# Shallower block buffers in the attention sums, and an earlier store in the plain convolution, of a four-layer graph network

## The chip, the cores and the metric

The kernel runs on one core of a Trainium2 chip. A core has a matrix engine (PE), a vector engine (DVE), a scalar engine (ACT), a general engine (POOL) and SyncE (SP), which here mostly issues DMA transfers. Every engine works through its own instructions in order and they synchronise through semaphores. The metric is the device time of one execution in microseconds (us); lower is better.

## The reference

The program is a graph network of four layers over 6250 nodes and 100,000 edges. Each node has 64 scalars and 32 three-vectors, so a row is 160 numbers wide. Layers 0 and 2 weigh each edge's value with a softmax over the edges that end in the same node (with 8 heads in layer 0 and 4 in layer 2) and add them up per node. Layers 1 and 3 form a product of gathered node rows, edge directions and edge weights and add it up per node. After each layer comes a residual and a layer norm. The parts that matter here are the weighted sum at the end of layer 0 (layer 2 has the same form), and the sum of layer 3:

```
a  = a / (segment_sum(a, edge_dst, num_segments=n)[edge_dst] + 1e-12)
ns = segment_sum(vs * a[..., None], edge_dst, num_segments=n)
nv = segment_sum(vv * a[..., None, None], edge_dst, num_segments=n)
...
w = silu(edge_scalars @ fcW1 / sqrt(RAD)) @ fcW2 / sqrt(HID)
xs, xv = f_s[edge_src], f_v[edge_src]
outA, outD = wA * xs * y0, wD * einsum('eud,ed->eu', xv, y1) / sqrt(3)
outB, outC = wB * xs * y1, wC * xv * y0
agg = segment_sum(concatenate([outA, outD, outB, outC]), edge_dst, num_segments=n)
```

## The kernel before

Edges are padded to 128 x 784 and sorted by destination. A block is four tiles of 128 edges (TM = 4), so there are NM = 196 blocks. A per-node sum is made by windows of 128 nodes: DVE compares each edge's key with the lane number, which gives a one-hot matrix `hot`, and PE multiplies it with the edge rows. Where a block holds edges of two windows it is visited twice, which makes V = 244 visits; `total` carries the running sum over visits (kept or zeroed by `keep`), and every visit's total is stored to the table `sums`. Node phases read `sums` afterwards.

The program runs its stages one after another with a barrier between them. The change touches two functions, which make three of the stages: `attention_sums` (once for layer 0, once for layer 2) and `plain_convolution` (layer 3). In both, the helper `steps` gives each engine one body per step. In step n the body handles visit n - skew for each of its parts, written `i_of(skew)`; a visit's buffer is u = i % RING. The steps in the middle are a hardware loop that is RING bodies long, with a branch at its end.

**attention_sums.** SP waits until visit i - RING has been weighted by DVE (`weighted_s`) and POOL (`weighted_v`), reads the block number from on-chip memory (`value_load`, line 1327), and issues three loads: the values (320 KB, line 1328), the keys (line 1329) and the softmax weights (line 1330). POOL waits for the three, shifts the keys (line 1344), makes three products (line 1348) and a copy (line 1350); that copy raises `weighted_v`. DVE makes one product (line 1364), the one-hot matrix (line 1367) and the total of the visit before (line 1374). PE does the four accumulating products (line 1392). ACT issues the store (line 1403). `val`, `pb`, `key` and `total` have RING = 4 buffers; `rel`, `hot`, `wv` and the two PSUM banks have two.

**plain_convolution.** The loop is deeper: TURN (skew 0), PRE (1), WEIGHTS (2), PRODUCT (3), SUM (4), TOTAL (5), STORE (6), with RING = 4. In a step SP first loads the edge rows of visit i (line 1582), after waits for `products` and `rel` of visit i - 4, then issues the store of visit i - 6 (line 1586), after a wait for its total. PE in a step works in this order: transpose of the loaded rows of visit i (line 1620, TURN), sum of visit i - 4 (line 1627), first weight product of i - 1 (line 1634), second weight product of i - 2 (line 1641). POOL gathers the source rows of visit i with four indirect transfers (line 1603). DVE in a step makes the products of visit i - 3 (lines 1684 to 1699; 1699 raises `products`), the one-hot matrix (line 1701), and then the total of visit i - 5 (line 1708).

Of the kernel before, what the change touches and what calls it, by code (L numbers as in the profile page):

```python
# [15 lines left out]
F32 = mybir.dt.float32  # L16
# [5 lines left out]
P = 128  # L22
# [1277 lines left out]
def attention_sums(nc, W, D, layer, H, tag):  # L1300
# [3 lines left out]
    with ExitStack() as ctx:  # L1304
        S = Names(nc, ctx, tag)
        sem = S.sem
        ring = lambda name, shape, n, dt=F32: [S.sb(f"{name}{u}", shape, dt) for u in range(n)]
# [10 lines left out]
        @block.sync  # L1318
        def _(sp):
            sp.dma_start(sums[0], W["zeros"][:, 0:width]).then_inc(sem("first"), 16)  # L1320

            def body(i_of):
                if m := i_of(0):
                    i, u, j = m
                    wait_apart(sp, sem("weighted_s"), i - RING + 1, sem("sp_passed"))
                    wait_apart(sp, sem("weighted_v"), i - RING + 1, sem("sp_passed"))
                    at = sp.value_load(W["block"][0:1, bass.ds(i, 1)], min_val=0, max_val=NM - 1)
                    sp.dma_start(val[u][:, :, :].rearrange("p t c -> p (t c)"), block_at(values, at)).then_inc(sem(f"in{u}"), 16)
                    sp.dma_start(key[u][:, :], block_at(targets, at)).then_inc(sem(f"in{u}"), 16)
                    sp.dma_start(pb[u][:, :, :].rearrange("p t h -> p (t h)"), block_at(weights, at)).then_inc(sem(f"in{u}"), 16)  # L1330

            steps(sp, V, LAST, body, RING)
            sp.wait_ge(sem("first"), 16)

        @block.gpsimd
        def _(pool):
            tt = nc.gpsimd.tensor_tensor

            def body(i_of):
                if m := i_of(0):  # L1340
                    i, u, j = m
                    wait_apart(pool, sem(f"in{u}"), (j + 1) * 48, sem("pool_passed"))
                    wait_apart(pool, sem("hot"), i - 1, sem("pool_passed"))
                    tt(rel[u % 2][:, :], key[u][:, :], W["shift"][:, bass.ds(i, 1)].to_broadcast([P, TM]), ALU.add).then_inc(sem("rel"), 1)
                    wait_apart(pool, sem("summed"), i - 1, sem("pool_passed"))
                    for d in range(3):
                        a = C0 + C1 * d
                        tt(wv[u % 2][:, :, a:a + C1].rearrange("p t (h c) -> p t h c", h=H),  # L1348
                           val[u][:, :, a:a + C1].rearrange("p t (h c) -> p t h c", h=H), bcast(pb[u][:, :, :], 3, HV), ALU.mult)
                    nc.gpsimd.tensor_copy(wv[u % 2][:, :, CX:width], pb[u][:, :, :]).then_inc(sem("weighted_v"), 1)  # L1350

            steps(pool, V, LAST, body, RING)

        @block.vector
        def _(dve):
            tt = nc.vector.tensor_tensor
            nc.vector.memset(total[RING - 1][:, :], 0.0).then_inc(sem("empty"), 1)

            def body(i_of):
                if m := i_of(0):  # L1360
                    i, u, j = m
                    dve.wait_ge(sem(f"in{u}"), (j + 1) * 48)
                    wait(dve, sem("summed"), i - 1)
                    tt(wv[u % 2][:, :, 0:C0].rearrange("p t (h c) -> p t h c", h=H), val[u][:, :, 0:C0].rearrange("p t (h c) -> p t h c", h=H),
                       bcast(pb[u][:, :, :], 3, HS), ALU.mult).then_inc(sem("weighted_s"), 1)
                    dve.wait_ge(sem("rel"), i + 1)
                    tt(hot[u % 2][:, :, :], bcast(W["lane"][:, :], 1, TM), bcast(rel[u % 2][:, :], 2, P), ALU.is_equal).then_inc(sem("hot"), 1)
                if m := i_of(1):
# [9 lines left out]
            steps(dve, V, LAST, body, RING)  # L1378

        @block.tensor  # L1380
        def _(pe):
            passed = sem("pe_passed")

            def body(i_of):
                if m := i_of(0):
# [5 lines left out]
                    for k in range(TM):  # L1391
                        last = nc.tensor.matmul(psS[u % 2][:, 0:width], hot[u % 2][:, k, :], wv[u % 2][:, k, :], start=(k == 0), stop=(k == TM - 1))  # L1392
                    last.then_inc(sem("summed"), 1)

            steps(pe, V, LAST, body, RING)

        @block.scalar
        def _(act):
# [5 lines left out]

            steps(act, V, LAST, body, RING)
            for u in range(RING):
                act.wait_ge(sem(f"stored{u}"), 16 * (V // RING))

# [1268 lines left out]
```

## Time and profile before

| | us |
|---|---|
| median of three runs | 12904.99 |
| lowest and highest of them | 12904.59, 12920.82 |
| the profiled execution's own time | 12904.59 |
| its span | 12902.5 |

| engine | busy us in the span | share |
|---|---|---|
| PE | 9885.7 | 77% |
| DVE | 8807.8 | 68% |
| POOL | 8182.8 | 63% |
| ACT | 4719.2 | 37% |

No engine is full over the whole span, since the stages have different limits. In time, attention_sums of layer 0 lies at 2980 to 3609 us, that of layer 2 at 10146 to 10756 us, and plain_convolution at 11016 to 12560 us. In the views below, "SPq" marks an instruction of SP's queue; in a timeline each row has its start, its duration, engine, line, operation, what it writes and reads, and in brackets how long the engine sat idle before it and what ended that. Times are from the start of the span.

### The profile page before, as it was taken

What the parts mean: (1) busy time and instruction counts of PE and PEld (TensorE: products, weight loads), DVE (VectorE), ACT (ScalarE), POOL (GpSimd) and SP (SyncE); (2) the same over time, 40 slices, a digit from 0 to 9 for tenths busy, and PEclk for the clock granted to TensorE, in tenths of its full rate; (3) what the DMA queues carried; (4) which work ended last, traced back from release to release, by engine and by line L of the source; (5) the groups of instructions that cost most, each with busy time, mean ns of one, the idle gap of its engine ahead of it and who ended that gap; (6) DMA issues with size and microseconds to landing.
All of it is one profiled execution on the core that took longest, in us unless ns stands there. A gap on an engine that the chain in (4) does not pass through costs nothing. (4 is left out here: it accounts for less than half of the span.)

```text
span 12902.5 us, 240346 instructions
## 1 busy us (share of the span) xinstructions
PE 9885.7 (77%) x54203; PEld 7990.2 (62%) x54203; DVE 8807.8 (68%) x21902; ACT 4719.2 (37%) x11245; POOL 8182.8 (63%) x8692
## 2 busy tenths in 40 slices
PE   2999999954555666666655699999999465899985
PEld 2888888854454322222224599999999354556654
DVE  4677777777643555555554599999999765667763
ACT  1455555530022222222212377777777001333331
POOL 4788888845733888888870366666665483566660
PEclk7788888877965777777775699999999786899995
DMA  3454545425610788888884222222222463233331
GB/s 90 107 114 115 114 114 115 114 69 138 169 46 19 128 131 132 131 131 131 131 136 146 71 76 74 73 75 75 74 74 66 105 170 82 77 87 88 90 88 44
DMA packets 1339117, 1294.03 MB, mean 100 GB/s; under 512 B 504078, under 2 KB 1142018, under 8 KB 1338374
## 3 DMA queue, kind: packets, MB, share of 16 engines
q0 software_dynamic: 347904, 594.12, 25.0%
q1 hardware_dynamic: 913612, 653.03, 18.9%
q10 hardware_dynamic: 77498, 45.68, 1.2%
q8 instruction: 44, 0.72, 0.0%
q14 instruction: 59, 0.48, 0.0%
HBM read 781.38 MB, written 510.73 MB: 100 GB/s over the span
## 5 line engine op out<-in xcount | busy, mean ns | idle before, releaser
L625 POOL DMA_INDIRECT e_gs<-tab_src,e_ix x1568 | 1730.4, 1104 | 933.8 <-DMA e_ix<-in_dst 515.7
L625 POOL DMA_INDIRECT e_gd<-tab_dst,e_ix x1568 | 1617.7, 1032 | 478.0 <-issue 478.0
L676 PE MATMUL e_psS<-e_rows,e_same 128*128 128x480 f32 x1568 | 1121.6, 882 | 862.6 <-DVE e_same L650 862.6
L694 POOL DMA_INDIRECT acc<-e_sums,e_row x784 | 1250.6, 1595 | 239.1 <-issue 200.0
L676 PEld LDWEIGHTS e_psS<-e_rows,e_same 128*128 128x128 f32 x1568 | 433.8, 294 | 1556.6 <-issue 1529.2
L581 PE MATMUL e_psF<-w_ident,e_F 128*128 128x128 f32 x7056 | 1339.6, 303 | 12.7 <-ACT e_FT L602 6.1
L608 ACT ACTIVATE e_O<-e_psO 128x352 f32<-128x352 f32 (+1 forms) x2352 | 1049.9, 446 | 763.5 <-PE e_psO L594 738.3
L1603 POOL DMA_INDIRECT e_g<-tab_src,e_er x976 | 968.6, 992 | 513.5 <-issue 286.3
L1392 PE MATMUL s_psS<-s_wv,s_hot 128*128 128x168 f32 (+1 forms) x3904 | 785.9, 355 | 628.6 <-POOL s_wv L1350 251.8
L602 ACT ACTIVATE e_FT<-e_psF 128x384 f32<-128x384 f32 x2352 | 1147.0, 488 | 308.9 <-PE e_psF L581 273.9
L1392 PEld LDWEIGHTS s_psS<-s_wv,s_hot 128*128 128x128 f32 x3904 | 677.1, 223 | 736.9 <-issue 545.7
L684 ACT ACTIVATE e_sums<-e_psS 128x480 f32<-128x480 f32 x784 | 447.8, 571 | 1526.7 <-PE e_psS L676 1526.7
L581 PEld LDWEIGHTS e_psF<-w_ident,e_F 128*128 128x128 f32 x7056 | 936.6, 162 | 108.7 <-issue 58.6
L625 POOL DMA_INDIRECT e_g<-tab_src,e_ix x784 | 824.2, 1051 | 248.7 <-issue 179.8
L2138 POOL TENSOR_TENSOR n_st<-n_st,w_half 128x8 f32<-128x8 f32 x70 | 113.5, 1638 | 1098.9 <-DVE n_st L2563 951.9
L1348 POOL TENSOR_TENSOR s_wv<-s_val,s_pb 128x128 f32<-128x128 f32 x1464 | 778.3, 558 | 29.4 <-PE s_psS L1392 28.1
L1627 PE MATMUL e_psS<-e_rows,e_hot 128*128 128x384 f32 x1952 | 766.2, 541 | 38.8 <-issue 36.7
L593 PE MATMUL e_psO<-w_l_t,e_FT 128*128 128x128 f32 x3136 | 726.8, 318 | 0.0
L1515 DVE TENSOR_TENSOR e_prod<-e_g,e_dirs 128x384 f32<-128x384 f32 x196 | 109.5, 559 | 881.7 <-DMA e_g<-tab_src,e_ix 881.7
L591 PE MATMUL e_psO<-w_l_t,e_FT 96*128 96x128 f32 x3136 | 686.4, 304 | 2.5 <-ACT e_O L608 1.7
L592 PE MATMUL e_psO<-w_l_x,e_FT 128*128 128x96 f32 x3136 | 630.6, 286 | 0.0
L594 PE MATMUL e_psO<-w_l_t,e_FT 96*128 96x96 f32 x3136 | 623.8, 284 | 0.0
(481 smaller groups left out, 25759.3 us busy)
## 6 DMA issues: line engine op xcount, KB each, us to landing
s_val<-val SPq DMA_DIRECT2D x488, 320.0 KB
val<-e_O SPq DMA_DIRECT2D x392, 320.0 KB, 2.6
acc<-w_zeros SPq DMA_DIRECT2D x392, 139.5 KB
n_ag<-acc SPq DMA_DIRECT2D x56, 960.0 KB
e_krow<-in_src_t SPq DMA_DIRECT2D x196, 256.0 KB
sums<-e_total SPq DMA_DIRECT2D x244, 192.0 KB
e_es<-in_es SPq DMA_DIRECT2D x196, 130.0 KB
e_gs<-tab_src,e_ix POOLq DMA_INDIRECT x1568
```

What stands on the lines that cost most here:

```text
L581: last = nc.tensor.transpose(psF[:, P * g:P * g + P], F[:, k, P * g:P * g + P], ident[:, :])
L591: nc.tensor.matmul(o[:, 0:scalars], f[0:96, 0:P], W[w + "_t0"][:, :], start=True, stop=True, skip_group_check=True)
L593: nc.tensor.matmul(o[:, x0:x0 + P], f[:, P:2 * P], W[w + "_t1"][:, :], start=False, stop=True, skip_group_check=True)
L602: nc.scalar.activation(FT[:, k, :], psF[:, 0:F_W], ACT.Copy).then_inc(S.sem(tag + "_FT"), 1)
L608: nc.scalar.activation(O[:, k, :], o[:, 0:width], ACT.Copy).then_inc(S.sem(tag + "_O"), 1)
L625: pool.indirect_dma_start(into[t][u][:, k, :], None, tables[t], bass.IndirectOffsetOnAxis(ix[u][:, t, k:k + 1], 0))\
L676: nc.tensor.matmul(psS[(k) % len(psS)], T["same"][u][:, k, :], values[:, k, :], start=True, stop=True)\
L694: pool.indirect_dma_start(acc[k], bass.IndirectOffsetOnAxis(T["row"][u][:, k:k + 1], 0), T["sums"][u][:, k, :], None, compute_op=ALU.add). ...
L1348: tt(wv[u % 2][:, :, a:a + C1].rearrange("p t (h c) -> p t h c", h=H), val[u][:, :, a:a + C1].rearrange("p t (h c) -> p t h c", h=H), bcas ...
L1392: last = nc.tensor.matmul(psS[u % 2][:, 0:width], hot[u % 2][:, k, :], wv[u % 2][:, k, :], start=(k == 0), stop=(k == TM - 1))
L1603: pool.indirect_dma_start(g[u][:, k, :], None, D["tab_src"], bass.IndirectOffsetOnAxis(er[u][:, k, 12:13].bitcast(I32), 0))\
L1627: last = nc.tensor.matmul(psS[u % 2][:, 0:width], hot[u % 2][:, k, :], rows[u % 2][:, k, :], start=(k == 0), stop=(k == TM - 1))
```

## The change

In attention_sums the ring goes from four buffers to two: `val`, `pb`, `key` and `total` lose half of their buffers, SP waits for visit i - 2 to be weighted before it loads visit i, and the loops of all five engines are two bodies long. In plain_convolution the step STORE is gone, and the store of a visit is issued in the step of its total, one step earlier (visit i - 5 beside the load of visit i). The rest of the program is the same. Its core:

```diff
-        RING = 4
-        val, pb, key = ring("val", [P, TM, CX], RING), ring("pb", [P, TM, H], RING), ring("key", [P, TM], RING, I32)
-        rel, hot, wv = ring("rel", [P, TM], 2, I32), ring("hot", [P, TM, P], 2), ring("wv", [P, TM, width], 2)
-        total = ring("total", [P, width], RING)
+        pair = lambda name, shape, dt=F32: [S.sb(f"{name}{u}", shape, dt) for u in range(2)]
+        val, pb, key = pair("val", [P, TM, CX]), pair("pb", [P, TM, H]), pair("key", [P, TM], I32)
+        rel, hot, wv = pair("rel", [P, TM], I32), pair("hot", [P, TM, P]), pair("wv", [P, TM, width])
+        total = pair("total", [P, width])
...
-                    wait_apart(sp, sem("weighted_s"), i - RING + 1, sem("sp_passed"))
-                    wait_apart(sp, sem("weighted_v"), i - RING + 1, sem("sp_passed"))
+                    wait_apart(sp, sem("weighted_s"), i - 1, sem("sp_passed"))
+                    wait_apart(sp, sem("weighted_v"), i - 1, sem("sp_passed"))
...
-            steps(sp, V, LAST, body, RING)
+            steps(sp, V, LAST, body)
...
-                    nc.vector.scalar_tensor_tensor(out=total[u][:, :], in0=total[(u - 1) % RING][:, :], scalar=W["keep"][:, bass.ds(i, 1)],
-                                                   in1=psS[u % 2][:, 0:width], op0=ALU.mult, op1=ALU.add).then_inc(sem("totals"), 1)
+                    nc.vector.scalar_tensor_tensor(out=total[u][:, :], in0=total[1 - u][:, :], scalar=W["keep"][:, bass.ds(i, 1)],
+                                                   in1=psS[u][:, 0:width], op0=ALU.mult, op1=ALU.add).then_inc(sem("totals"), 1)
...
-    TURN, PRE, WEIGHTS, PRODUCT, SUM, TOTAL, STORE = 0, 1, 2, 3, 4, 5, 6
-    LAST, RING = STORE, 4
+    TURN, PRE, WEIGHTS, PRODUCT, SUM, TOTAL = 0, 1, 2, 3, 4, 5
+    LAST, RING = TOTAL, 4
...
-                if m := i_of(STORE):
+                if m := i_of(TOTAL):
                     i, u, j = m
                     wait_apart(sp, sem("totals"), i + 1, sem("sp_passed"))
```

On SP, at the start of attention_sums of layer 0, the queue before the change holds this; the digit behind `s0_val`, `s0_key` and `s0_pb` is the buffer.

```order
L1328 DMA s0_val3<-val 128x640
L1329 ISA
L1329 DMA s0_key3<-dst_sorted 128x4
L1330 ISA
L1330 DMA s0_pb3<-probs_8 128x32
L106 UNCONDITIONAL_BRANCH
L106 ISA
L1327 ISA
L1327 TENSOR_LOAD w_block
L1327 ISA x2
L1328 ISA
L1328 DMA s0_val0<-val 128x640
```

After the change the same place on SP (where the lines are one lower) holds this:

```order
L1327 DMA s0_val1<-val 128x640
L1328 ISA
L1328 DMA s0_key1<-dst_sorted 128x4
L1329 ISA
L1329 DMA s0_pb1<-probs_8 128x32
L1326 TENSOR_LOAD w_block
L1326 ISA x2
L1327 ISA
L1327 DMA s0_val0<-val 128x640
```

The first buffer is used again after the second load, not after the fourth; the instructions of one visit are the same.

On SP, at the first store of plain_convolution, before the change (`e3_er` are the loaded edge rows, `sums3<-e3_total0` is the store of visit 0):

```order
L1582 DMA e3_er1<-edge_rows 128x64
L1581 TENSOR_LOAD w_block
L1581 ISA x2
L1582 ISA
L1582 DMA e3_er2<-edge_rows 128x64
L1586 DMA sums3<-e3_total0 128x384
```

and after it:

```order
L1581 DMA e3_er1<-edge_rows 128x64
L1585 DMA sums3<-e3_total0 128x384
L1580 TENSOR_LOAD w_block
L1580 ISA x2
L1581 ISA
L1581 DMA e3_er2<-edge_rows 128x64
```

The store of visit 0, and the wait for its total, now stand ahead of the load of visit 6 (the second use of `e3_er2`) instead of behind it, and so for every visit after. PE, DVE, ACT and POOL keep their order in this stage.

## Rows read from the trace of the kernel before

**Rows 1.** Windows of attention_sums (layer 0) and plain_convolution; columns named in the first line.
```profile
core 0: us, PE busy (x) PEld busy (x) DVE busy (x) ACT busy (x) POOL busy (x), PEclk, DMA share, GB/s
2980.00:3609.00 629.00, 390.66 (x1952) 333.63 (x1952) 406.38 (x732) 0.00 (x0) 487.50 (x1220) 0.89 0.63 168
...
11016.00:12560.00 1544.00, 1429.60 (x6100) 930.17 (x6100) 1085.37 (x2440) 510.01 (x1465) 1025.68 (x1220) 0.94 0.33 88
```

**Rows 2.** Line 1328, block loads: attention_sums of layer 0, then of layer 2 (ns min/median/max).
```profile
L1328 SPq DMA_DIRECT2D s_val<-val x244: 333/338/354, 2980.5 to 3599.8; - x122
...
L1328 SPq DMA_DIRECT2D s_val<-val x244: 332/333/355, 10146.2 to 10748.1; - x122
```

**Rows 3.** Timeline, layer 0 first block: start us, us, engine, line [idle before <-releaser].
```profile
2980.49 0.35 SPq L1328 DMA_DIRECT2D s_val<-val  x1
...
2981.57 0.33 SPq L1330 DMA_DIRECT2D s_pb<-probs  x1
...
2983.82 0.19 POOL L1344 TENSOR_TENSOR s_rel<-s_key,w_shift 128x4 int32<-128x4 int32 x1 [206.46 <-DMA s_pb<-probs]
```

**Rows 4.** Timeline, layer 0 in its loop: three blocks of SP and POOL.
```profile
3303.16 0.34 SPq L1328 DMA_DIRECT2D s_val<-val  x1
...
3304.19 0.33 SPq L1330 DMA_DIRECT2D s_pb<-probs  x1
...
3304.60 0.20 POOL L1344 TENSOR_TENSOR s_rel<-s_key,w_shift 128x4 int32<-128x4 int32 x1 [0.50 <-DMA s_pb<-probs]
...
3305.99 0.34 SPq L1328 DMA_DIRECT2D s_val<-val  x1
3306.30 0.21 POOL L1350 COPY s_wv<-s_pb 128x32 f32<-128x32 f32 x1
...
3306.97 0.20 POOL L1344 TENSOR_TENSOR s_rel<-s_key,w_shift 128x4 int32<-128x4 int32 x1 [0.46 <-DMA s_pb<-probs]
3307.03 0.33 SPq L1330 DMA_DIRECT2D s_pb<-probs  x1
...
3310.02 0.20 POOL L1344 TENSOR_TENSOR s_rel<-s_key,w_shift 128x4 int32<-128x4 int32 x1 [1.15 <-DMA s_pb<-probs]
```

**Rows 5.** Groups by line, POOL in attention_sums of layer 0: xcount | busy, mean ns | idle.
```profile
L1348 POOL TENSOR_TENSOR s_wv<-s_val,s_pb 128x128 f32<-128x128 f32 x732 | 393.0, 564 | 10.9 <-PE s_psS L1392 10.8
L1350 POOL COPY s_wv<-s_pb 128x32 f32<-128x32 f32 x244 | 64.6, 265 | 0.0
L1344 POOL TENSOR_TENSOR s_rel<-s_key,w_shift 128x4 int32<-128x4 int32 x244 | 54.6, 224 | 329.8 <-DMA s_pb<-probs 316.4 <-issue 7.1 <-PE s_psS L1392 5.1
```

**Rows 6.** Line 1708, totals of plain_convolution, first and last start.
```profile
L1708 DVE SCALAR_TENSOR_TENSOR e_total<-e_total,w_keep,e_psS x244: 598/604/614, 11043.9 to 12559.4; 128x384 f32<-128x384 f32 x122
```

**Rows 7.** Line 1582, block loads of plain_convolution: who waited for them.
```profile
  PE e_psE L1620: 77.2, 106
```

**Rows 8.** Timeline, plain_convolution in its loop: SP, DVE and PE.
```profile
11800.32 0.34 SPq L1582 DMA_DIRECT2D e_er<-edge_rows  x1
...
11802.32 0.27 PE L1620 MATMUL e_psE<-w_ident,e_er 128*64 128x128 f32 x1 [0.40 <-DMA e_er<-edge_rows]
...
11804.52 0.28 DVE L1699 TENSOR_TENSOR e_rows<-e_psW,e_dot 128x128 f32<-128x128 f32 x1
...
11805.33 0.60 DVE L1708 SCALAR_TENSOR_TENSOR e_total<-e_total,w_keep,e_psS 128x384 f32<-128x384 f32 x1
...
11805.77 0.33 SPq L1582 DMA_DIRECT2D e_er<-edge_rows  x1
...
11806.43 0.35 SPq L1586 DMA_DIRECT2D sums<-e_total  x1
...
11806.78 1.56 PE L1641 MATMUL e_psW<-w_l_fc,e_h 64*128 64x192 f32 x8
...
11810.95 0.28 DVE L1699 TENSOR_TENSOR e_rows<-e_psW,e_dot 128x128 f32<-128x128 f32 x1
```

**Rows 9.** Window of plain_convolution at a high granted clock.
```profile
11800.00:12000.00 200.00, 183.25 (x821) 120.75 (x819) 146.92 (x331) 68.76 (x198) 136.84 (x165) 0.98 0.34 92
```

More of the change, by code:

```diff
@@ L1306, in attention_sums @@
         sem = S.sem
-        ring = lambda name, shape, n, dt=F32: [S.sb(f"{name}{u}", shape, dt) for u in range(n)]
-        RING = 4
-        val, pb, key = ring("val", [P, TM, CX], RING), ring("pb", [P, TM, H], RING), ring("key", [P, TM], RING, I32)
-        rel, hot, wv = ring("rel", [P, TM], 2, I32), ring("hot", [P, TM, P], 2), ring("wv", [P, TM, width], 2)
-        total = ring("total", [P, width], RING)
+        pair = lambda name, shape, dt=F32: [S.sb(f"{name}{u}", shape, dt) for u in range(2)]
+        val, pb, key = pair("val", [P, TM, CX]), pair("pb", [P, TM, H]), pair("key", [P, TM], I32)
+        rel, hot, wv = pair("rel", [P, TM], I32), pair("hot", [P, TM, P]), pair("wv", [P, TM, width])
+        total = pair("total", [P, width])
         psS = [S.ps(f"psS{u}", [P, 512]) for u in range(2)]
@@ L1343, in body @@
                     wait_apart(pool, sem("hot"), i - 1, sem("pool_passed"))
-                    tt(rel[u % 2][:, :], key[u][:, :], W["shift"][:, bass.ds(i, 1)].to_broadcast([P, TM]), ALU.add).then_inc(sem("rel"), 1)
+                    tt(rel[u][:, :], key[u][:, :], W["shift"][:, bass.ds(i, 1)].to_broadcast([P, TM]), ALU.add).then_inc(sem("rel"), 1)
                     wait_apart(pool, sem("summed"), i - 1, sem("pool_passed"))
@@ L1347, in body @@
                         a = C0 + C1 * d
-                        tt(wv[u % 2][:, :, a:a + C1].rearrange("p t (h c) -> p t h c", h=H),
+                        tt(wv[u][:, :, a:a + C1].rearrange("p t (h c) -> p t h c", h=H),
                            val[u][:, :, a:a + C1].rearrange("p t (h c) -> p t h c", h=H), bcast(pb[u][:, :, :], 3, HV), ALU.mult)
-                    nc.gpsimd.tensor_copy(wv[u % 2][:, :, CX:width], pb[u][:, :, :]).then_inc(sem("weighted_v"), 1)
-            steps(pool, V, LAST, body, RING)
+                    nc.gpsimd.tensor_copy(wv[u][:, :, CX:width], pb[u][:, :, :]).then_inc(sem("weighted_v"), 1)
+            steps(pool, V, LAST, body)
         @block.vector
@@ L1356, in _ @@
             tt = nc.vector.tensor_tensor
-            nc.vector.memset(total[RING - 1][:, :], 0.0).then_inc(sem("empty"), 1)
+            nc.vector.memset(total[1][:, :], 0.0).then_inc(sem("empty"), 1)
             def body(i_of):
@@ L1363, in body @@
                     wait(dve, sem("summed"), i - 1)
-                    tt(wv[u % 2][:, :, 0:C0].rearrange("p t (h c) -> p t h c", h=H), val[u][:, :, 0:C0].rearrange("p t (h c) -> p t h c", h=H),
+                    tt(wv[u][:, :, 0:C0].rearrange("p t (h c) -> p t h c", h=H), val[u][:, :, 0:C0].rearrange("p t (h c) -> p t h c", h=H),
                        bcast(pb[u][:, :, :], 3, HS), ALU.mult).then_inc(sem("weighted_s"), 1)
                     dve.wait_ge(sem("rel"), i + 1)
-                    tt(hot[u % 2][:, :, :], bcast(W["lane"][:, :], 1, TM), bcast(rel[u % 2][:, :], 2, P), ALU.is_equal).then_inc(sem("hot"), 1)
+                    tt(hot[u][:, :, :], bcast(W["lane"][:, :], 1, TM), bcast(rel[u][:, :], 2, P), ALU.is_equal).then_inc(sem("hot"), 1)
                 if m := i_of(1):
@@ L1373, in body @@
                     dve.sem_inc(sem("dve_passed"), 1)
-                    nc.vector.scalar_tensor_tensor(out=total[u][:, :], in0=total[(u - 1) % RING][:, :], scalar=W["keep"][:, bass.ds(i, 1)],
-                                                   in1=psS[u % 2][:, 0:width], op0=ALU.mult, op1=ALU.add).then_inc(sem("totals"), 1)
+                    nc.vector.scalar_tensor_tensor(out=total[u][:, :], in0=total[1 - u][:, :], scalar=W["keep"][:, bass.ds(i, 1)],
+                                                   in1=psS[u][:, 0:width], op0=ALU.mult, op1=ALU.add).then_inc(sem("totals"), 1)
             dve.wait_ge(sem("empty"), 1)
-            steps(dve, V, LAST, body, RING)
+            steps(dve, V, LAST, body)
         @block.tensor
@@ L1391, in body @@
                     for k in range(TM):
-                        last = nc.tensor.matmul(psS[u % 2][:, 0:width], hot[u % 2][:, k, :], wv[u % 2][:, k, :], start=(k == 0), stop=(k == TM - 1))
+                        last = nc.tensor.matmul(psS[u][:, 0:width], hot[u][:, k, :], wv[u][:, k, :], start=(k == 0), stop=(k == TM - 1))
                     last.then_inc(sem("summed"), 1)
-            steps(pe, V, LAST, body, RING)
+            steps(pe, V, LAST, body)
         @block.scalar
@@ L1403, in body @@
                     act.dma_start(sums[bass.ds(i + 1, 1), :, :].rearrange("o p c -> (o p) c"), total[u][:, :]).then_inc(sem(f"stored{u}"), 16)
-            steps(act, V, LAST, body, RING)
-            for u in range(RING):
-                act.wait_ge(sem(f"stored{u}"), 16 * (V // RING))
+            steps(act, V, LAST, body)
+            for u in range(2):
+                act.wait_ge(sem(f"stored{u}"), 16 * (V // 2))
 def cross_convolution(nc, W, D, gather_by, sum_by, tag):
```

## The prediction

> **What bounds the kernel now.** I read the windows first, to see whether an engine is full in the three stages that the change touches. In attention_sums of layer 0, 629 us hold 487.5 us of POOL, 406.4 of DVE and 390.7 of PE, and the DMA engines are busy 0.63 of the time [rows 1]: nothing is full. plain_convolution is another case: PE is busy 1429.6 of 1544 us there [rows 1], so it is nearly full. All else in the program is untouched.
>
> Then the pace. SP's first and last load of attention_sums lie 619.3 us apart in layer 0 and 601.9 in layer 2 [rows 2]; by 243 steps that is 2.55 and 2.48 us a visit. The timeline says what sets it. Call k the visit that POOL starts at 3304.60. Visit k+1 has its weights issued at 3304.19 and starts on POOL at 3306.97; visit k+2 has its values issued at 3305.99, its weights at 3307.03, and starts at 3310.02. Before each start POOL sat idle for that transfer (0.50, 0.46 and 1.15 us) [rows 4]. So a visit is loaded about one visit ahead of its use, though four buffers would let SP run three ahead. SP is not held by a buffer; it is its own pace that is the limit: 1.03 us from values to weights, 2.83 us from one visit's values to the next (a step with the loop's branch in it) [rows 4]. POOL's own work is (393.0 + 64.6 + 54.6) / 244 = 2.10 us a visit [rows 5], under the pace of 2.55.
>
> In plain_convolution the totals run from 11043.9 to 12559.4 us [rows 6], 6.24 us a visit. At a granted clock of 0.98, 821 PE instructions pass in 200 us [rows 9], and a visit has 6100 / 244 = 25 of them [rows 1], so 6.09 us a visit. PE waited 106 times, 77.2 us in all, for SP's load [rows 7]: its first instruction of a step is the transpose of what was just loaded, and everything else of PE's step stands behind it.
>
> **Part one: two buffers in attention_sums.** No instruction of a visit goes or comes; a wait tightens. With two buffers the load of k+2 needs POOL's copy of k. That copy ends at 3306.30 + 0.21 = 3306.51, and the load was issued at 3305.99 [rows 4], before that. So the wait binds at once, and a loop through SP, DMA and POOL closes over two visits. Its terms:
> - End of the copy to the issue of the values. No row of this stage shows SP woken by a wait. plain_convolution has the same sequence (two waits, the block number, the issue): products end at 11804.52 + 0.28 = 11804.80, the load is issued at 11805.77 [rows 8]: 0.97 us.
> - Values to weights: 1.03 us [rows 4].
> - Weights issued to POOL's start: 2.25 us for the first visit, with little else in flight and no loop registers [rows 3]; 2.78 and 2.99 us in the loop, where SP's next values transfer overlaps it [rows 4]. After the change the next transfer is further off, but the loop's registers stay. I take 2.6.
> - POOL's start to the copy's end: 3304.60 to 3306.51, 1.91 us [rows 4], against a mean of 2.10 [rows 5]. I take 2.0.
>
> Sum 6.60 us for two visits, 3.30 for one. SP's own 2.83 and POOL's 2.10 fit inside, and so does the branch, which SP passes while it would wait. That is 0.75 us more in layer 0 and 0.82 in layer 2, by 243: 183 + 200 = 383 us. The bounds: (0.97 + 1.03 + 2.25 + 1.91) / 2 = 3.08 us, which gives 129 + 147 = 276; and (0.97 + 1.03 + 2.99 + 2.10) / 2 = 3.55, which gives 243 + 259 = 502. Fewer buffers for `total` cost nothing: a store has two visits, 6.6 us, to land.
>
> The Trainium skill, DMA: Bandwidth & Descriptors, section Anatomy of one DMA, splits the time of one transfer into a fixed 2.0 us and its bytes by 436 GB/s; for the values that would be an estimate of 2.75 us from their issue. The trace has 2983.82 - 2980.49 = 3.33 us from that issue to POOL's start, with two more transfers between [rows 3], so it does not agree. By the page the loop would be (0.97 + 2.75 + 2.0) / 2 = 2.86 us and this part only about 170 us.
>
> **Part two: the store one step earlier in plain_convolution.** In a step DVE ends the products (11804.80), then the one-hot matrix, then the total of visit i - 5 (11805.33 + 0.60 = 11805.93, so 1.13 us later) [rows 8]. Before, SP issues the next load 0.97 us after the products, and the store behind it finds its total done. Now the store stands ahead of that load in SP's order, and its total is the one that DVE only just makes. Queued behind the waiting store is the next load, and behind that PE's transpose and POOL's gathers. New path from the products' end to the load: 1.13 to the total; from there to the store's issue I take 11806.43 - 11805.77 - 0.33 = 0.33 us, the gap between load and store today; 0.35 for the store's issue; 0.97 for the load's own sequence [all rows 8]. Sum 2.78 us, 1.81 later than now.
>
> What that costs depends on a loop over two visits: products' end, load, transpose, the rest of PE's step up to the last weight product, products again. Load to transpose 11800.32 to 11802.32, 2.00 us; transpose to the end of the weight products 11802.32 to 11806.78 + 1.56 = 11808.34, 6.02 us; from there to the products' end 11810.95 + 0.28 = 11811.23, 2.89 us [rows 8]. Today: 0.97 + 2.00 + 6.02 + 2.89 = 11.88, 5.94 a visit, just below the 6.09 that is seen, so there is next to no slack. After: 13.69, 6.85 a visit at full clock. Today's mean is 6.24 against 6.09 at clock 0.98; when PE has slack in its step some of that 0.15 is absorbed, and I add 0.10: 6.95. That is 0.71 more, by 243: 173 us. Bounds: a store that issues right at its total and a landing with 0.3 us of PE's restart saved give 6.6 (88 us); 7.2 (233 us) if slow-clock steps count in full and landings lengthen by 0.5. POOL's gathers start later by the same 1.81 us, but feed products three steps on, which hides them. Draining one step less at the end saves under 10 us once.
>
> **Sum.** 12904.6 (the profiled execution, 0.4 below the median of 12905.0) + 383 + 173 = 13,461; I say 13,460.
>
> **Rivals.**
> - The store's new place costs nothing, because PE, busy 93% of its stage, hides it. Only part one pays: 13,288. For it: PE is nearly full. Against: PE already waits in 106 of 244 steps for that load [rows 7].
> - PE's clock falls in plain_convolution, as PE now idles more. It is granted 0.94 there, and 0.89 in attention_sums where PE is busy 62% [rows 1]. Between 0.98 and 0.94 a visit grows by 0.15 us; a fall to 0.80 would be 0.53 more on 243, so 13,590. With a fall only to 0.89 it is 46 us, inside my range. The Trainium skill, TensorE: Matmul & The Clock Gate, section What's actually happening, says "the default state is throttled, and activity releases the throttle"; by that rule the two windows agree in direction.
> - Two buffers suffice. In this kernel that would mean that SP's pace of 2.55 stays the longest, and only part two pays: 13,078. It needs a loop under 5.1 us, so 1.1 us from the weights' issue to POOL against the least seen, 2.25 [rows 3]. With it goes the case that neither wait binds, about 12,905. The Trainium skill, Trainium Kernel Development and Optimization, section Best Practices, has two buffers as the remedy ("Double-buffer for performance"), which would be this rival.
> - Faster: neither wait binds, and plain_convolution, with its earlier store, runs at its loop of 5.94 instead of 6.24, which is 73 us less, 12,832. It decides whether a load waits for a total at all; the order of queue and timeline speaks against it.
>
> **How the numbers follow.** Forecast 0.70; store hidden 0.10; clock falls far 0.10; two buffers suffice, part two pays 0.05; no change 0.03; faster 0.02. A measurement of this kernel can tell about 0.2%, 26 us, from no change. So faster 0.02, within 0.03, slower 0.95. The bounds of the two parts added give 12904.6 + 364 = 13,269 to 12904.6 + 735 = 13,640; both at the same end is unlikely, so the range is 13,290 to 13,605, which takes in most of the second rival and the edge of the first.
>
> **What would show it.** In attention_sums: visits 3.1 to 3.5 us apart; SP's values about 1 us after POOL's copy; POOL idle above 1 us before each start; a lower DMA share than 0.63. In plain_convolution: the store ahead of the load, the load some 2.8 us after the products; PE waiting for the load in nearly every step, about 1 us; visits 6.8 to 7.1 apart. I am wrong if POOL's waits do not grow, if weights land in under 2.2 us, or if the granted clock of plain_convolution falls below 0.88.

## The result and the profile after

The changed kernel takes 13,738.9 us in the median of four runs (13,729.6 to 13,761.2), against 12,912.9 us for the kernel before in the same session: 1.064 times as long, 95% interval 1.062 to 1.066. The forecast was 13,460 us with a range up to 13,605. Direction and place were right, the size was not: 826 us slower, where 555 were forecast.

The three windows below are those of attention_sums (layer 0, then layer 2) and plain_convolution in the changed kernel; columns are as in [rows 1].

```profile
2979.00:3804.00 825.00, 590.65 (x1952) 500.25 (x1952) 410.26 (x731) 0.00 (x0) 464.93 (x1220) 0.56 0.49 128
10334.00:11158.00 824.00, 592.35 (x1952) 503.49 (x1952) 408.54 (x732) 0.00 (x0) 457.68 (x1220) 0.54 0.49 125
11414.00:13388.00 1974.00, 1618.03 (x6100) 1011.29 (x6100) 1084.87 (x2441) 509.56 (x1465) 1004.72 (x1220) 0.82 0.25 69
```

Attention sums have the same 1952 PE instructions, in 825 us instead of 629. No engine is full: POOL's busy share falls from 78% to 56% and DVE's from 65% to 50%. PE's rises from 62% to 72% for the same instructions, as its granted clock is 0.56 there, where [rows 1] has 0.89. plain_convolution has its same 6100, in 1974 us instead of 1544, and its granted clock is 0.82, where [rows 1] has 0.94. The first and last starts of the loads of the two attention stages and of the totals give the pace, as in [rows 2] and [rows 6]:

```profile
L1327 SPq DMA_DIRECT2D s_val<-val x244: 332/339/355, 2979.7 to 3795.0; - x122
```

```profile
L1327 SPq DMA_DIRECT2D s_val<-val x244: 332/337/357, 10334.7 to 11148.6; - x122
```

```profile
L1707 DVE SCALAR_TENSOR_TENSOR e_total<-e_total,w_keep,e_psS x244: 599/604/615, 11442.4 to 13387.7; 128x384 f32<-128x384 f32 x122
```

The view of who waited for the plain convolution's loads has, where [rows 7] had 77.2 us in 106 waits:

```profile
  PE e_psE L1619: 338.9, 122
```

| stage | us a visit before | forecast | after | cost, 243 visits |
|---|---|---|---|---|
| attention_sums, layer 0 | 2.55 | 3.30 | 815.3 / 243 = 3.36 | 196 |
| attention_sums, layer 2 | 2.48 | 3.30 | 813.9 / 243 = 3.35 | 212 |
| plain_convolution | 6.24 | 6.95 | 1945.3 / 243 = 8.01 | 430 |

The three sum to 838 us; the spans differ by 13,735.7 - 12,902.5 = 833. So, to some 5 us, nothing was lost or won elsewhere. The attention part is within 7% of its forecast of 383 us (408). The plain convolution cost 430 us where 173 were forecast: the miss is there.

In attention_sums of layer 0 the loop can be read off as forecast. These are POOL and SP in the timeline (start, duration, queue or engine, line, and in brackets the idle time before):

```profile
3303.35 0.21 POOL L1349 COPY s_wv<-s_pb 128x32 f32<-128x32 f32 x1
...
3304.58 0.34 SPq L1327 DMA_DIRECT2D s_val<-val  x1
...
3305.64 0.33 SPq L1329 DMA_DIRECT2D s_pb<-probs  x1
...
3308.59 0.20 POOL L1343 TENSOR_TENSOR s_rel<-s_key,w_shift 128x4 int32<-128x4 int32 x1 [1.60 <-DMA s_pb<-probs]
...
3310.28 0.21 POOL L1349 COPY s_wv<-s_pb 128x32 f32<-128x32 f32 x1
```

Copy ends 3303.56, values issued 3304.58 (1.02 us later; 0.97 taken), weights 3305.64 (1.06; 1.03), POOL starts on that visit at 3308.59 (2.95; 2.6), copy ends 3310.49 (1.90; 2.0): 6.93 us over two visits in this instance, 6.71 in the mean of the stage. POOL sat idle 1.60 us for the transfer. Over the whole stage it waited for nothing else (the first 208 us of this idle time lie before the stage's first visit):

```profile
L1343 POOL TENSOR_TENSOR s_rel<-s_key,w_shift 128x4 int32<-128x4 int32 x244 | 49.1, 201 | 560.8 <-DMA s_pb<-probs 560.8
```

The plain convolution shows what the forecast did not have:

```profile
12200.89 0.28 DVE L1698 TENSOR_TENSOR e_rows<-e_psW,e_dot 128x128 f32<-128x128 f32 x1
...
12201.69 0.60 DVE L1707 SCALAR_TENSOR_TENSOR e_total<-e_total,w_keep,e_psS 128x384 f32<-128x384 f32 x1
...
12202.03 1.56 PE L1640 MATMUL e_psW<-w_l_fc,e_h 64*128 64x192 f32 x8
...
12202.53 0.36 SPq L1585 DMA_DIRECT2D sums<-e_total  x1
...
12204.40 0.35 SPq L1581 DMA_DIRECT2D e_er<-edge_rows  x1
...
12206.57 0.39 PE L1619 MATMUL e_psE<-w_ident,e_er 128*64 128x128 f32 x1 [2.98 <-DMA e_er<-edge_rows]
...
12207.23 4.87 PE L1626 MATMUL e_psS<-e_rows,e_hot 128*128 128x384 f32 x8 [0.27 <-DVE e_hot L1700]
...
12207.84 0.36 SPq L1585 DMA_DIRECT2D sums<-e_total  x1
...
12209.35 0.33 SPq L1581 DMA_DIRECT2D e_er<-edge_rows  x1
...
12213.04 1.56 PE L1640 MATMUL e_psW<-w_l_fc,e_h 64*128 64x192 f32 x8
...
12214.54 0.30 PE L1619 MATMUL e_psE<-w_ident,e_er 128*64 128x128 f32 x1
...
12214.67 2.75 PE L1626 MATMUL e_psS<-e_rows,e_hot 128*128 128x384 f32 x8
```

Products end at 12201.17 and the total at 12202.29. The store is issued at 12202.53, right after the total; the load comes 1.87 us behind the store, at 12204.40. PE finished its step at 12203.59 and stands 2.98 us before the transpose at 12206.57. Then the sum of eight instructions takes 4.87 us. The next step's transpose, at 12214.54, waits for nothing, and its sum takes 2.75. So PE's wait doesn't spread evenly: it comes in every other step (122 waits in 244 steps, 2.8 us each), and the sum that follows it runs for most of its length at the lower of the clock's two levels, 1.2 GHz instead of 2.4.

This is no accident of one step. Of the sums that the stage's timeline shows whole, the 118 behind a wait took 4.1 to 5.5 us, 5.0 in the mean, and the 124 without one 2.75 to 2.85.

The kernel before has the same pattern, weaker: behind 103 waits of 0.66 us in the mean, 47 sums took more than 3 us, and the mean of the 103 is 3.58.

### The profile page after: what moved, and what is told of

Same layout as the page of the kernel before. It is cut to its first block and busy times, and to the rows that moved or that the text cites. A ratio compares the mean times of both kernels' runs of the same rounds, so it can differ in the third digit from the quotient of the medians.

```text
span 13735.7 us, 242376 instructions
## 1 busy us (share of the span) xinstructions
PE 10467.3 (76%) x54203; PEld 8391.8 (61%) x54203; DVE 8817.4 (64%) x21902; ACT 4716.7 (34%) x11245; POOL 8106.9 (59%) x8692
## 5 line engine op out<-in xcount | busy, mean ns | idle before, releaser
L1391 PE MATMUL s_psS<-s_wv,s_hot 128*128 128x168 f32 (+1 forms) x3904 | 1183.0, 481 | 639.9 <-POOL s_wv L1349 357.8
L1602 POOL DMA_INDIRECT e_g<-tab_src,e_er x976 | 940.0, 963 | 963.6 <-DVE e_rows L1698 665.1
L1391 PEld LDWEIGHTS s_psS<-s_wv,s_hot 128*128 128x128 f32 x3904 | 1003.7, 316 | 818.6 <-issue 624.0
L1626 PE MATMUL e_psS<-e_rows,e_hot 128*128 128x384 f32 x1952 | 941.0, 641 | 21.9 <-DVE e_hot L1700 12.3
L1343 POOL TENSOR_TENSOR s_rel<-s_key,w_shift 128x4 int32<-128x4 int32 x488 | 98.0, 201 | 1142.1 <-DMA s_pb<-probs 1142.0
L2255 ACT ACTIVATE n_sT<-n_psA 64x512 f32<-64x512 f32 x70 | 41.4, 591 | 1962.2 <-PE n_psA L2151 1960.9
L1626 PEld LDWEIGHTS e_psS<-e_rows,e_hot 128*128 128x128 f32 x1952 | 471.8, 254 | 360.5 <-issue 251.7
```

Of the source, the lines that this page charges most:

```text
L1391: last = nc.tensor.matmul(psS[u][:, 0:width], hot[u][:, k, :], wv[u][:, k, :], start=(k == 0), stop=(k == TM - 1))
L1602: pool.indirect_dma_start(g[u][:, k, :], None, D["tab_src"], bass.IndirectOffsetOnAxis(er[u][:, k, 12:13].bitcast(I32), 0))\
```

## The experiments

Each is compared with the kernel before on the same chip. The theory: (1) in the attention sums a loop SP, DMA, POOL over two visits closes; (2) in the plain convolution the wait for the total stands ahead of the next load in SP's queue, PE's whole step stands behind that load, and the gap lowers PE's clock, which lengthens the loop again. The rivals are named with each.

**One part alone, e1 and e2.** e1 takes only the new `attention_sums`, e2 only the new `plain_convolution`.

> Only the two-buffer attention sums, with the plain convolution of the kernel before. Theory A, the two parts are independent: visits 3.35 us apart in both attention stages as in the changed kernel, plain convolution back at 6.24, so before + 408 us, ratio 1.032. Theory B, part of the plain convolution's loss comes from the attention change (another placement in memory, another state of the clock): plain convolution stays well above 6.24 us a visit and the sum is above 1.045.

> Only the earlier store in the plain convolution, with four buffers in the attention sums. Theory A: visits 8.0 us apart in that stage, the attention stages at 2.55 and 2.48, before + 430 us, ratio 1.033. Theory B, the parts act on each other: a ratio under 1.02.

Measured: e1 1.031 (1.029 to 1.032), 3.34 and 3.33 us a visit in the attention stages and 6.30 in the plain convolution; e2 1.033 (1.032 to 1.035), 8.01 us a visit there. The two excesses, 0.031 and 0.033, add up to the 0.064 of the whole change. Within these intervals the parts don't act on each other.

**Wait or buffers, e5 and e6.** Both keep four buffers and the loop of four visits of the kernel before, and alter only what SP waits for (e5 below; e6 has `i - 2`).

```diff
-                    wait_apart(sp, sem("weighted_s"), i - RING + 1, sem("sp_passed"))
-                    wait_apart(sp, sem("weighted_v"), i - RING + 1, sem("sp_passed"))
+                    wait_apart(sp, sem("weighted_s"), i - 1, sem("sp_passed"))
+                    wait_apart(sp, sem("weighted_v"), i - 1, sem("sp_passed"))
```

> The kernel before, with its four buffers and its four-visit loop in the attention sums, but SP waits as with two (visit i - 2 weighted). Theory A, only that wait closes the loop: 3.35 us a visit in both attention stages as with two buffers, before + 400 us, ratio 1.031. Theory B, the shorter hardware loop with its branch every two visits, or the reuse of the buffers, has a share: visits under 3.1 us.

> As the run before it, but SP waits for visit i - 3, the depth that three buffers would give. Theory A: the loop of 6.7 us is spread over three visits, 2.2 us each, under SP's own pace, so nothing changes: 2.55 and 2.48 us a visit, ratio 1.000 within 0.003. Theory B, each visit of depth lost costs alike: half of the loss, ratio 1.015.

Measured: e5 1.032 (1.029 to 1.036), e6 1.0015 (0.9997 to 1.0032). The loads of layer 0 in e5, and then in e6:

```profile
L1328 SPq DMA_DIRECT2D s_val<-val x244: 333/338/354, 2984.3 to 3793.1; - x122
```

```profile
L1328 SPq DMA_DIRECT2D s_val<-val x244: 332/338/354, 2984.5 to 3604.8; - x122
```

808.8 / 243 = 3.33 us a visit and 620.3 / 243 = 2.55. The wait alone makes the whole loss; the hardware loop's length and the number of buffers have no share. A depth of three hides the loop fully, since 6.7 us over three visits is 2.2, under the pace of 2.55. The cost of depth is a step, not a slope.

**What lands last, e7.** The changed kernel with the values issued behind keys and weights (the line of the values moves below the other two).

> The changed kernel, with the large values transfer of the attention sums issued after keys and weights instead of ahead of them. Theory A, the large transfer's landing is what POOL waits for (3.3 to 3.8 us from its own issue), so issuing it 1.03 us later lengthens the loop by up to 1 us for two visits: 3.6 to 3.85 us a visit, 13,740 plus 120 to 240 us. Theory B, the last issue of the three sets the time whichever it is, 2.7 us before POOL starts: 3.35 us a visit, no change.

Measured: 1.075 (1.071 to 1.078) against before, where the changed kernel has 1.064; 3.60 and 3.58 us a visit, by the trace 116 us more in the two stages. In its timeline POOL now waits for the values:

```profile
3302.77 0.34 SPq L1327 DMA_DIRECT2D s_key<-dst_sorted  x1
...
3303.83 0.33 SPq L1329 DMA_DIRECT2D s_val<-val  x1
...
3306.92 0.20 POOL L1343 TENSOR_TENSOR s_rel<-s_key,w_shift 128x4 int32<-128x4 int32 x1 [2.18 <-DMA s_val<-val]
```

From the values' issue to POOL's start 3.09 us, against the 2.25 to 2.99 that the small weights took as the last issue in [rows 3, 4]. With the large transfer first, part of its landing lies under the issue of the two small ones. The loop grows by 0.5 us for two visits, at the low end of what theory A allowed.

**What set the pace before: e15, e9, e13, e16.** The prediction's first step was that SP's own instructions set the 2.55 us. e15 reads the block number twice, which makes SP alone slower:

```diff
+                    at = sp.value_load(W["block"][0:1, bass.ds(i, 1)], min_val=0, max_val=NM - 1)
                     at = sp.value_load(W["block"][0:1, bass.ds(i, 1)], min_val=0, max_val=NM - 1)
```

> The kernel before, with the block number read twice by SP in each visit of the attention sums, which adds nothing but about 0.55 us of SP's own instructions. Theory A, SP's own pace set these stages: 3.05 to 3.1 us a visit instead of 2.55 and 2.48, before plus 250 to 290 us, ratio 1.020. Theory B, landings or bandwidth set them and SP has room: visits stay at 2.5, ratio 1.000.

Measured: 1.0255 (1.024 to 1.027). Its loads of layer 0:

```profile
L1329 SPq DMA_DIRECT2D s_val<-val x244: 332/333/358, 2981.1 to 3736.0; - x122
```

754.9 / 243 = 3.11 us a visit, 0.56 more than before; layer 2 has 3.05, 0.58 more. What SP gained in instructions, the stage gained in time: SP had no room. That settles the direction. Relieving SP was harder. e9 takes keys and weights from SP and gives them to ACT's queue:

```diff
-                    sp.dma_start(key[u][:, :], block_at(targets, at)).then_inc(sem(f"in{u}"), 16)
-                    sp.dma_start(pb[u][:, :, :].rearrange("p t h -> p (t h)"), block_at(weights, at)).then_inc(sem(f"in{u}"), 16)
...
             def body(i_of):
+                if m := i_of(0):
+                    i, u, j = m
+                    wait_apart(act, sem("weighted_s"), i - RING + 1, sem("act_passed"))
+                    wait_apart(act, sem("weighted_v"), i - RING + 1, sem("act_passed"))
+                    at = act.value_load(W["block"][0:1, bass.ds(i, 1)], min_val=0, max_val=NM - 1)
+                    act.dma_start(key[u][:, :], block_at(targets, at)).then_inc(sem(f"in{u}"), 16)
+                    act.dma_start(pb[u][:, :, :].rearrange("p t h -> p (t h)"), block_at(weights, at)).then_inc(sem(f"in{u}"), 16)
                 if m := i_of(1):
```

> The kernel before, with keys and weights of the attention sums loaded by ACT's queue instead of SP's; four buffers as before. Theory A, SP's own pace of about 2.5 us sets these stages: with 1.03 us less on SP, the pace falls to what POOL (2.1 us and its waits) or ACT's queue allows, 2.1 to 2.3 us a visit, before minus 100 to 200 us, ratio 0.985 to 0.992. Theory B, the landing of the transfers (or their bandwidth) sets it: 2.5 us a visit stays, ratio 1.000.

Measured: 1.152 (1.150 to 1.155), far outside both theories: 6.4 us a visit. The edit repeats the fault of the change's second part: ACT's load of visit i + 1 stands behind its store of visit i - 1, which waits for a total that DVE makes in the step of visit i, behind that visit's one-hot matrix.

```profile
3306.74 0.38 DVE L1372 SCALAR_TENSOR_TENSOR s_total<-s_total,w_keep,s_psS 128x168 f32<-128x168 f32 x1
...
3307.43 0.36 ACTq L1408 DMA_DIRECT2D sums<-s_total  x1
...
3308.79 0.34 ACTq L1403 DMA_DIRECT2D s_key<-dst_sorted  x1
3309.29 0.34 ACTq L1404 DMA_DIRECT2D s_pb<-probs  x1
...
3312.25 0.20 POOL L1342 TENSOR_TENSOR s_rel<-s_key,w_shift 128x4 int32<-128x4 int32 x1 [4.65 <-DMA s_pb<-probs]
...
3313.28 0.38 DVE L1372 SCALAR_TENSOR_TENSOR s_total<-s_total,w_keep,s_psS 128x168 f32<-128x168 f32 x1
```

Total 3306.74, store 3307.43, keys 3308.79, weights 3309.29, POOL 3312.25, next total 3313.28: a loop over one visit, 6.54 us, with four buffers and all of them useless. e13 puts ACT's store three steps behind instead of one (`i_of(3)`, LAST = 3):

> The kernel before, with keys and weights of the attention sums loaded by ACT's queue, and ACT's store three steps behind the load instead of one, so that no load on ACT stands behind a wait for a total just being made. Theory A, SP's own pace of 2.5 us set these stages in the kernel before: now 2.1 to 2.4 us a visit, before minus 70 to 180 us, ratio 0.986 to 0.995. Theory B, landings or bandwidth set it: 2.5 us a visit stays, ratio 0.998 to 1.003. Theory C, the 6.4 us a visit of the run with ACT loads came from loading through ACT itself and not from its order: above 3 us a visit.

Measured: 1.012 (1.011 to 1.014), 690.8 / 243 = 2.84 us a visit. None of the three theories' numbers. It rules out that ACT's queue as such costs 6.4, but SP's relief brought nothing. In 600 us of its trace POOL waits for the weights, which ACT now issues, and for PE's sum as well:

```profile
POOL s_rel L1342 <- DMA s_pb<-probs: 78.2, 71, 3.0
...
POOL s_rel L1342 <- PE s_psS L1390: 48.9, 25, 2.3
POOL s_wv L1346 <- PE s_psS L1390: 46.1, 57, 1.5
```

(The numbers are us in total, times, longest.) Which of the two sets the 2.84 us was not taken apart. e16 leaves the weights with SP and gives ACT the keys only:

> The kernel before, with only the keys of the attention sums loaded by ACT's queue (0.5 us less on SP, and less on ACT than when it loaded the weights too), ACT's store three steps behind. Theory A, the slower of the two issuing queues sets the pace (SP 2.0, ACT 2.1 to 2.3 us): 2.2 to 2.4 us a visit, before minus 60 to 150 us, ratio 0.988 to 0.996. Theory B, landings or another wait on ACT set it: 2.5 us or more, ratio 1.000 or above.

Measured: 1.0016 (1.0004 to 1.0028), 2.57 and 2.55 us a visit. So SP had no room (e15), but with 0.5 us less on it nothing is won: something else holds the stage at the same pace. In 600 us of e16 (3000 to 3600) POOL waits 70 times for the keys from ACT, 63.3 us in all, and 55 times for PE's sum, 55.2 us. Which of them holds e16 stays open.

**Whose queue the store is in, e4.** The changed kernel with the plain convolution's store moved from SP to the end of ACT's step, at the same TOTAL step.

> The changed kernel with the store of the plain convolution issued by ACT in the step of the total, so that no wait stands ahead of SP's load. Theory A, the wait in SP's queue is the cause: loads again 0.97 us after the products, 6.1 to 6.3 us a visit, 13,740 minus about 430 us. Theory B, the cause is the store itself, or one step less in the pipeline: visits stay above 7 us.

Measured: 1.033 (1.031 to 1.035) against before, the ratio of the attention part alone (e1 has 1.031); 1521.5 / 243 = 6.26 us a visit, as before the change. Store, step and pipeline depth are those of the changed kernel. Only the queue that the store stands in differs, and that is the whole cost.

**The gap and the clock, e3 and e11.** Six small matmuls per step (12 PE instructions in the trace) go to PE in the changed kernel, into the bank that the next sum overwrites. In e3 they stand ahead of the wait for the load, in e11 behind the transpose:

```diff
+                if m := i_of(SUM):
+                    i, u, j = m
+                    wait_apart(pe, sem("totals"), i - 1, passed)
+                    for _ in range(6):
+                        nc.tensor.matmul(psS[u % 2][0:64, 0:P], W["ident"][:, 0:64], W["ident"][:, :], start=True, stop=True)
                 if m := i_of(TURN):
```

> The changed kernel with six small extra matmuls on PE ahead of the wait for the load, into a bank that the next sum overwrites; they fill about 1.3 us of PE's idle gap of 3 us in every other step. Theory A, the idle gap lets PE's clock fall and the slow sum behind it lengthens the loop: with the gap filled the sum takes 2.8 us again instead of 4.9 to 5.3, and visits come 7.0 to 7.3 us apart (loop 3.15 + 2.1 + 6.0 + 2.9 = 14.1 for two), 13,740 minus some 180 to 240 us. Theory B, the gap and the clock are only a companion of the wait: visits stay at 8.0 us, or grow, since PE has more to do.

> The changed kernel with the same six extra matmuls on PE as in the filled one, but behind the wait for the load (between transpose and sum), so that PE does the same extra work while its idle gap stays. Theory A, the gap ahead of the step is what lowers the clock: the clock still falls, the loop grows by the extra work, 8.0 to 9.0 us a visit, 13,740 or up to 200 us more. Theory B, the extra work itself keeps the clock up wherever it stands: 7.0 to 7.6 us a visit, 13,740 minus 100 to 250 us.

Measured: e3 1.046 (1.044 to 1.048) against before, so 0.018 under the changed kernel although PE does more; 1696.5 / 243 = 6.98 us a visit, 249 us less in the stage. e11 1.063 (1.061 to 1.066), 8.02 us a visit. The window of each one's stage, e3 first:

```profile
11436.00:13132.00 1696.00, 1672.35 (x8929) 1187.43 (x8928) 1075.15 (x2413) 513.74 (x1442) 1020.91 (x1197) 1.00 0.28 79
```

```profile
11460.00:13409.00 1949.00, 1806.87 (x8930) 1280.99 (x8928) 1073.94 (x2413) 504.19 (x1442) 1018.80 (x1197) 0.94 0.26 69
```

And the PE rows of e11's timeline:

```profile
12202.51 2.85 PE L1631 MATMUL e_psS<-e_rows,e_hot 128*128 128x384 f32 x8
...
12208.86 0.27 PE L1619 MATMUL e_psE<-w_ident,e_er 128*64 128x128 f32 x1 [1.00 <-DMA e_er<-edge_rows]
12209.06 2.82 PE L1624 MATMUL e_psS<-w_ident 128*64 128x128 f32 x12
12211.82 3.15 PE L1631 MATMUL e_psS<-e_rows,e_hot 128*128 128x384 f32 x8
```

In e3 the load, the transpose and the sum of one step are these:

```profile
12202.71 0.34 SPq L1581 DMA_DIRECT2D e_er<-edge_rows  x1
...
12204.91 0.27 PE L1624 MATMUL e_psE<-w_ident,e_er 128*64 128x128 f32 x1
...
12205.37 2.82 PE L1631 MATMUL e_psS<-e_rows,e_hot 128*128 128x384 f32 x8 [0.18 <-issue]
```

The transpose comes 2.20 us behind its load, as late as in the changed kernel (2.17), but the sum takes 2.82 us instead of 4.87. With the gap filled the granted clock is 1.00, and the loop runs at 6.98. Behind the wait the same work goes into the loop (1.52 us at the full clock, twice in two visits but once in the loop) and part of the gap stays; the time is that of theory A, the clock only in part: it is 0.94 over the stage, not 0.82, and PE, with more to do, now waits 1.00 us where it waited 2.98 (1.14 against 2.78 in the mean of the stage). After that wait the extra matmuls take 2.82 us instead of 1.52, and the sum 3.15. So the slow stretch still follows the wait, but behind a shorter wait it is shorter. Part of what theory B says, that the extra work itself keeps the clock up, is not excluded. e11 alone would not have separated clock and work; e3 does, as it has the same extra work and the shorter time.

**PE's order, e8 and e12.** PE's sum of visit i - 4 goes ahead of its transpose of the fresh rows (the block `i_of(SUM)` moves above `i_of(TURN)`), in the changed kernel (e8) and in the kernel before (e12).

> The changed kernel, with PE's sum of visit i - 4 ahead of its transpose of the freshly loaded rows in each step of the plain convolution, so that 2.8 us of work covers the landing. Theory A, what costs is that all of PE's step is queued behind the late load: PE waits under 1 us a step, its clock stays up, visits 6.0 to 6.3 us apart, 13,740 minus about 430 us. Theory B, the load's lateness itself is the limit, wherever PE waits for it: above 7 us a visit.

> The kernel before, with only PE's sum ahead of its transpose in the plain convolution. Theory A, the wait for the load was also what kept the kernel before from PE's own 5.5 us: 5.6 to 5.7 us a visit instead of 6.24, before minus 130 to 150 us, ratio 0.989. Theory B, PE was full at 93% and the waits only moved: ratio above 0.997.

Measured: e8 1.020 (1.016 to 1.023) against before, 1362.3 / 243 = 5.61 us a visit. e12 12,698.1 us, ratio 0.980 (0.978 to 0.982): faster than either kernel, 5.36 us a visit. Its window:

```profile
11043.00:12346.00 1303.00, 1301.13 (x6019) 882.40 (x6017) 1072.40 (x2414) 513.25 (x1442) 1032.36 (x1198) 1.00 0.38 103
```

PE is busy all the time and at full clock. In e8, the early store is still there, and costs 0.25 us a visit instead of 1.77: the sum covers the late landing. Both gained more than their theory A said (6.0 to 6.3 us for e8, 5.6 to 5.7 for e12).

**Both together, e10, e14, e17.** Each combines the sum placed first with one of the ACT variants (e9, e13, e16).

> The kernel before, with ACT issuing keys and weights in the attention sums, and PE's sum ahead of its transpose in the plain convolution. Theory A, both waits found were real and add up: the saving of the ACT loads plus 244 visits at 5.6 to 5.7 us instead of 6.24, 130 to 150 us; before minus 230 to 350 us, ratio 0.973 to 0.982. Theory B, one of the two gains is lost to the other's queue or clock: ratio above 0.985.

> The kernel before, with both: keys and weights loaded by ACT with the store three steps behind, and PE's sum ahead of its transpose in the plain convolution. Theory A, the two add up: 252 us from the sum first plus what the run before it saves, ratio 0.966 to 0.975. Theory B, only the sum counts: ratio 0.980.

> The kernel before, with the keys of the attention sums loaded by ACT as in the run before it, and PE's sum ahead of its transpose in the plain convolution. Theory A: the two gains add, ratio 0.969 to 0.977. Theory B: only the sum counts, 0.980 or above.

Measured: 1.130, 0.996 (0.995 to 0.998) and 0.986 (0.984 to 0.987). Each is about 0.02 below its ACT variant (1.152, 1.012, 1.002): the sum's gain stands in each, and the ACT variants bring nothing. The expectations of e10 and e14 fell with those of e9 and e13. For e17 the theory that only the sum counts held. e12 stays the best kernel.

## Why the prediction was wrong, and where it was right

- *What bounds the attention sums.* Right in the main. SP had no room (e15), though it was not the only thing at that pace (e16), and a loop over two visits took its place, at 3.35 us against 3.30 taken (e5 shows that the wait alone does it). Terms: 1.02, 1.06, 2.95, 1.90 in the instance shown, for 0.97, 1.03, 2.6, 2.0. The landing was taken a little low; the part cost 408 us against 383.
- *The store in SP's queue.* The path was right (e4), two of its pieces were off. Total to store 0.24 us (0.33 taken); store to load 1.87 us with the loop's branch and 1.51 without, for 0.35 + 0.97 = 1.32. Products to load 3.23 us in the instance shown, 2.78 taken: 0.45 for two visits, some 0.2 a visit and 55 us.
- *The term that failed: transpose to the end of the weight products, 6.02 us.* It was read from a step at full clock [rows 8] and used for every step. The sum of that step, in the kernel before, is this row:

```profile
11803.01 2.82 PE L1627 MATMUL e_psS<-e_rows,e_hot 128*128 128x384 f32 x8 [0.43 <-issue]
```

It was one of the 56 among 103 behind a wait that ran at 3 us or less, so the step was already a fast one for the kernel before. In the changed kernel the step that waits runs from 12206.57 to 12213.04 + 1.56 = 12214.60, 8.03 us, because its sum runs 4.87 us instead of 2.8. That is 2.0 us in the loop of two visits, 1.0 a visit, 244 us. With the mean of the 118 slow sums, 5.0 us, it would be 1.1 a visit. e3 bears it out: with the clock held up the stage took 249 us less. With both corrections, the load's landing of 2.17 us and the last term as it was taken (2.89; 2.90 in this instance) the loop is 3.23 + 2.17 + 8.03 + 2.89 = 16.3, 8.2 a visit, for the 8.01 seen. The 0.10 us a visit that the prediction added for the kernel's own mean is no part of this. e3 ran at 6.98, beside the 6.85 that the sum had given at full clock; as that sum lacked 0.2 us a visit between products and load, the closeness is in part luck.
- *The rival of the falling clock* named the mechanism and was given 0.10, at a price of 0.53 us for a fall to 0.80. The clock fell to 0.82 and cost about 1.0. The price was wrong because it went by a mean over the stage in a PE-bound regime. Here every slow stretch follows the wait and so falls on the very step that is in the loop. The prediction also supposed the wait to be about 1 us in nearly every step; it was 2.8 us in every other one, since the loop binds every second visit and the visit between rides on PE's order. Its own sign of being wrong, a granted clock under 0.88, came about. What the runs show is that the slow stretch stands behind the wait. Whether the length of one wait or PE's share of idle time decides how far the clock falls is not shown; the table in the last section lines the runs up. The Trainium skill, TensorE: Matmul & The Clock Gate, section What's actually happening, has activity release the throttle; the runs of that table agree in direction.
- *Two buffers suffice; store hidden; faster.* None came about. For the first, depth three would have sufficed (e6).
- *The attention stages' own clock* fell further, from 0.89 to 0.56, and no cost of it shows: the terms without PE give the pace, and all of POOL's idle time is put down to the weights and none of it to PE.
- *The estimate from the page on transfers.* The Trainium skill, DMA: Bandwidth & Descriptors, section Anatomy of one DMA, states its fit (2.0 us and the bytes by 436 GB/s) for transfers that POOL issues. SP issues these, so the estimate of 2.75 us for the values was carried over to another path. It was also set against the wrong interval: the 3.33 us end at a start that the weights released, 2.25 us after their own issue [rows 3], so they say nothing against it. And the loop of 2.86 us left out that the weights are issued 1.03 us behind the values. By the same fit they land 1.03 + 2.04 = 3.07 us after the values' issue, and the estimate from the page becomes (0.97 + 3.07 + 2.0) / 2 = 3.02 us a visit and 245 us for this part, not 170. The part cost 408 us. In e7, where the values are issued last, it is 3.09 us from their issue to POOL's start, with POOL's own waking in it. The forecast used none of these figures.

## What to carry to other kernels

In an in-order queue, look not only at what an instruction waits for but at what stands behind it: here a store was moved one step up, behind a total that was only just being made. It held back the next load, and through it the matrix engine's whole step. Put work that is already fed ahead of work that waits for a landing; here that one exchange on PE won 2%, though the stage looked 93% full. When a forecast makes the matrix engine wait, ask in which step the wait falls and what the clock does behind it, and price the loop with the slow step in it. Read such a step more than once: durations of the same instructions behind a wait and without one tell whether the clock already falls there.

## What the runs showed of the hardware

PE's granted clock in the plain convolution, beside its waits for the load and its busy share in the stage (a slow instruction counts as busy for longer):

| run | PE's waits for the load, us each | busy share of PE | granted clock | us a visit |
|---|---|---|---|---|
| e12 (sum first, on the kernel before) | 2 in all | 100% | 1.00 | 5.36 |
| e3 (filled ahead of the wait) | 3 in all | 99% | 1.00 | 6.98 |
| e8 (sum first, on the changed kernel) | 6 in all | 98% | 1.00 | 5.61 |
| before | 106 of 0.73 | 93% | 0.94 | 6.24 |
| e4 (store on ACT) | 122 of 0.71 | 93% | 0.94 | 6.26 |
| e11 (filled behind the wait) | 128 of 1.14 | 93% | 0.94 | 8.02 |
| changed | 122 of 2.78 | 82% | 0.82 | 8.01 |

The clock is high where waits are few, and lowest where they are longest. It goes with the busy share just as well, and these runs don't tell the two apart.

In the kernel before, the waits were only 77.2 us in all [rows 7], yet without them the stage took (6.24 - 5.36) x 243 = 213 us less, and its clock rose from 0.94 to 1.00. The slow sums behind the waits were worth (3.58 - 2.82) x 103, some 80 us more; how the rest divides was not taken apart. And an issuing queue is a resource with a pace of its own: one DMA issue with its registers takes about 0.5 us of it (1.03 us for two in [rows 4]), and the read of a block number with its assertion 0.56 us (e15).
